# Four edits to a one-core transformer block: where the expert eviction stands, how far gathers run ahead, who norms behind the first experts, and when the second variance root is taken

## What was changed

Four edits, in six functions:

1. In the DVE loop of the experts, the eviction of entry k - 2 stands ahead of the add of entry k - 3. The load of the add's tile number stays ahead of both. In round NR = 23 the numbers for two adds are loaded, and both adds stand behind the eviction. The last add uses the fixed tile 15 and loads no number. There are three buffers `YS` instead of two.
2. Gather i waits for i - 3 transpositions instead of i - 7 (AHEAD = 4 instead of 8).
3. Behind the first layer's experts POOL norms chunks 2 and 3, once chunks 0 and 1 are normed, instead of DVE.
4. There ACT takes the second variance root ahead of the second square instead of behind it.

```diff
-NY = 2
+NY = 3
...
-AHEAD = 8
+AHEAD = 4
...
-            def add_own(i):
-                tau = dve.value_load(TAU[0:1, i:i + 1], min_val=0, max_val=NT - 1)
+            def tile_reg(i):
+                return dve.value_load(TAU[0:1, i:i + 1], min_val=0, max_val=NT - 1)
+
+            def add_own(i, tau):
+
                 dve.wait_ge(s["out"], i + 1)
                 at_least(dve, s["y"], i)
-                row = UV[:, bass.ds(tau * (2 * P) + P, P)]
+                row = YROW[NT - 1] if tau is None else UV[:, bass.ds(tau * (2 * P) + P, P)]
...
-                if k >= 3:
-                    add_own(k - 3)
+                if 3 <= k <= NR:
+                    tau = tile_reg(k - 3)
+                if k == NR:
+                    next_tau = tile_reg(k - 2)
                 if k >= 2:
                     evict(k - 2)
-            add_own(NR - 1)
+                if 3 <= k <= NR:
+                    add_own(k - 3, tau)
+                if k == NR:
+                    add_own(k - 2, next_tau)
+            add_own(NR - 1, None)
...
             square(0)
+            deviation(act, s, 4, NT, 2)
             square(1)
-            deviation(act, s, 4, NT, 2)
...
             scaled(0)
-            ln_hat(dve, s, X, False, 8, 12)
             scaled(1)
             mean_square(2)
-            ln_hat(dve, s, X, False, 12, NT)
             scaled(2)
...
         def b_pre_pool(pool, s):
+            pool.wait_ge(s["hat"], 8)
+            ln_hat(pool, s, X, False, 8, NT)
```

## The computation

```python
x = x + attn_a(_layernorm(x), ...)   # causal attention, one head of 128
x = x + ffn(_layernorm(x), ...)      # first layer
x = x + attn_b(_layernorm(x), ...)   # causal latent attention, 16 heads of 8, RMS norms of q and k
x = x + ffn(_layernorm(x), ...)      # second layer, the same weights

def ffn(x):
    hn = _layernorm(x, ln1_g, ln1_b)
    x = x + attention(hn) @ wo + bo              # 16 heads of 8, no mask
    hn2 = _layernorm(x, ln2_g, ln2_b).reshape(-1, h)
    idx = argmax(hn2 @ gate_w + gate_b)          # one of 8 experts for each token
    mid = relu(einsum('th,ehf->etf', hn2, w1) + b1[:, None, :])   # f = 512
    y = einsum('etf,efh->eth', mid, w2) + b2[:, None, :]
    return x + y[idx, arange(tokens)]
```

## The kernel as it stood

| What | us |
|---|---|
| Timed runs, median of 3 (lowest to highest) | 686.66 (685.08 to 688.59) |
| The profiled execution's own time | 691.15 |
| Its span | 689.4 |
| PE busy in the span | 590.4 (86%) |
| DVE busy | 489.0 (71%) |
| ACT busy | 391.4 (57%) |
| POOL busy | 216.0 (31%) |
| PE's busy tenths in the slices that begin at 224 and 620 us, two of 40 | 6 and 5 |

### One profiled run, no edit

The page is one execution under the profiler, slowest core; times in us unless marked ns, Lnnn a source line. Parts: engine busy times, 40 slices in busy tenths (PEclk is TensorE's granted clock), DMA queues, the critical chain, the costliest instruction groups (busy, mean ns, idle before and its releaser), DMA issues.

```text
span 689.4 us, 15329 instructions
## 1 busy us (share of the span) xinstructions
PE 590.4 (86%) x5153; PEld 398.7 (58%) x5157; DVE 489.0 (71%) x1214; ACT 391.4 (57%) x828; POOL 216.0 (31%) x372
## 2 busy tenths in 40 slices
PE   5989789999985699577689999888989999855995
PEld 3756245656545499455356556555546665453995
DVE  5576968888866377479756677687867888663675
ACT  2647057777761265227456677776777777611552
POOL 4902900000000625303434334454222321006244
PEclk9988789999996699879899999999999999966899
DMA  3175773344004210202763433535333640042101
GB/s 97 3 233 146 159 191 70 87 96 99 4 2 123 84 41 32 66 27 82 195 178 71 90 82 77 132 78 137 72 97 83 146 96 5 2 123 84 41 28 36
DMA packets 56469, 60.23 MB, mean 87 GB/s; under 512 B 10121, under 2 KB 48937, under 8 KB 53225
## 3 DMA queue, kind: packets, MB, share of 16 engines
q1 hardware_dynamic: 52968, 52.56, 31.1%
q0 software_dynamic: 2560, 6.30, 3.0%
q10 hardware_dynamic: 864, 0.39, 0.2%
HBM read 39.96 MB, written 18.87 MB: 85 GB/s over the span
## 4 chain that ended last, share of the span: by engine, by line
PE 58%; DVE 14%; issue 7%; ACT 7%; DMA 6%; DVEq 3%; POOL 3%; another core or an unknown queue 1%; SPq 1%; ACTq 0%; POOLq 0%
PE bank L790 13%; PE bank L757 10%; PE bank L728 8%; PE bank L806 3%; DMA QS<-MT 3%; PE bank L741 3%; PE bank L1338 2%; PE bank L315 2%; DMA KS<-k_parts 2%; PE bank L820 2%; ACT PR L886 2%; DVE PR L1459 2%; PE bank L1327 2%; PE bank L743 1%; PE bank L320 1%
## 5 line engine op out<-in xcount | busy, mean ns | idle before, releaser
L886 ACT ACTIVATE PR<-bank 128x512 f32<-128x512 f32 (+1 forms) x384 | 208.2, 562 | 108.4 <-PE bank L757 98.4
L962 DVE TENSOR_REDUCE MN<-bank 128x2 f32<-128x512 f32 x256 | 167.8, 687 | 46.1 <-PE bank L728 44.6
L757 PE MATMUL bank<-QS,KS 128*128 128x256 bf16 (+1 forms) x768 | 140.7, 266 | 14.0 <-ACT PR L886 10.1
L790 PE MATMUL bank<-PR,VP 128*32 128x256 f32 (+1 forms) x1536 | 116.6, 376 | 2.5 <-POOL PR L1047 1.8
L728 PE MATMUL bank<-KS,QS 126*128 126x256 bf16 x512 | 101.3, 280 | 5.6 <-DVE MN L962 5.2
L757 PEld LDWEIGHTS bank<-QS,KS 128*128 128x128 bf16 x768 | 69.9, 99 | 39.1 <-ACT PR L886 20.3
L949 DVE TENSOR_REDUCE MN<-bank 128x2 f32<-128x512 f32 (+1 forms) x96 | 64.3, 687 | 37.8 <-PE bank L743 37.1
L728 PEld LDWEIGHTS bank<-KS,QS 126*128 126x128 bf16 x512 | 43.0, 104 | 39.8 <-DVE MN L962 22.0
L1058 POOL COPY VP<-UV 128x64 f32<-128x64 f32 x64 | 15.0, 240 | 157.5 <-PE bank L790 157.5
L1327 PE MATMUL bank<-PR 128*128 128x128 f32 x368 | 53.6, 289 | 6.6 <-issue 6.2
L1338 PE MATMUL bank<-W,PR 128*128 x368 | 54.5, 293 | 4.6 <-issue 2.8
(11 more groups left out here) (279 smaller groups left out, 952.3 us busy)
## 6 DMA issues: line engine op xcount, KB each, us to landing
QS<-q_parts SPq DMA_DIRECT2D x66, 192.0 KB
KS<-k_parts SPq DMA_DIRECT2D x66, 192.0 KB
q_parts<-QP SPq DMA_DIRECT2D x24, 192.0 KB, 4.7
k_parts<-KP SPq DMA_DIRECT2D x10, 384.0 KB, 4.9
q_parts<-QP SPq DMA_DIRECT2D x24, 128.0 KB, 4.5
W<-in_w SPq DMA_DIRECT2D x1, 2048.0 KB, 12.7
hat_rows<-X SPq DMA_DIRECT2D x8, 256.0 KB, 3.3
hat_rows<-HAT SPq DMA_DIRECT2D x8, 256.0 KB, 3.7
```

The source lines that it names most:

```text
L757: last = pe.matmul(d, KS[:, bass.ds(slot_of(b) + n * S + kt * P, P)], QS[:, bass.ds(slot_of(b) + n * S + lo, S - lo)], start=True, stop=True)
L790: last = pe.matmul(bank[4 if q < 2 else 7][32 * j:32 * j + 32, lo:S], VP[:, (kt * H + h) * 32:(kt * H + h + 1) * 32], PR[:, (n % 8) * CH + ...
L886: act.activation(PR[:, (n % 8) * CH:(n % 8) * CH + w], bank[2 + n % 2][:, 0:w], ACT.Exp, scale=HEAD_SCALE).then_inc(s["exped"], 1)
L962: dve.tensor_reduce(out=o, in_=bank[n % 2][:, :].rearrange("p (t k) -> p t k", k=S), axis=AX_X, op=ALU.max, negate=True).then_inc(s["maxed ...
```

## On the chip

New time over old: 0.9847, so faster.

The changed kernel takes 676.7 us (median of 4 executions, 669.9 to 678.35) beside 686.53 for the kernel before: ratio 0.9847, 95% interval 0.9802 to 0.9892. A second series gave 675.81 beside 688.93, again 0.9847 (0.9798 to 0.9895). That is some 10 us gained, where 6.5 were forecast. Both times are inside the stated range of 675 to 687.5.

What follows compares the result with a forecast made beforehand. Bound: expert-loop starts, where unbroken gathers on POOL delay news between engines, 13.85 us lost in both layers. Timed: 686.66 - 5.0 (gathers) - 2.4 (behind first experts) + 0.9 (reordered eviction) = 680.2; range 675 to 687.5.

Steps and rivals of the forecast that it cites:

- 3.7 per layer: Start of each expert loop: loop resumes 5.0 us earlier, less 1.3 of PE work still to do; 7.4 in both layers.
- The 2.6 us: Start of the expert loops: after the last gather of the unbroken row, all engines go on some 2.6 us later.
- the discount to 68%: Expert loops' start: if profiling adds to the stalls, 9.36 of 13.85 us are in timed runs; 7.4 becomes 5.0.
- the 4.49 us: Whole kernel before: profiled execution 691.15 against timed median 686.66, 4.49 less, perhaps added by the profile to the stalls.
- Rival E: Expert loops' start: with fewer gathers open the stall goes altogether, 9.4 us instead of 5.0, so 675.8; chance 0.08.
- The forecast's own range: Whole kernel: 676 (7.4 and 4.1 gained) to 683.5 (2 us less from the stall, 1.5 less behind the experts).
- Rival B: Expert loops' start: the stall is not the gathers' and goes on; only other parts count, 685.2; chance 0.22.
- the code that comes late by itself: Expert loops' start: a late instruction block stalls all engines at the same code whatever the gathers do; 685.2.
- Rival C: POOL's wait before each paced gather: late news makes PE wait 2.25 us per four tiles, 698.7, slower; chance 0.12.
- My sentence on the first scatter: POOL in the expert loops: the first scatter comes some tiles later but catches up before the end; cost 0.

## Afterwards

### Why the prediction was right, and where its sizes were not

The ratios of all combinations that were run:

| | neither | behind alone | reordering alone | both |
|---|---|---|---|---|
| gathers eight ahead | 1 | 0.9982 | 1.0053 | 1.0013 |
| gathers four ahead | 0.9883 | 0.983 | not run | 0.9847 |

Differences of two of them, times 687 us, are the parts. By the ratios' intervals each is uncertain by 2.5 to 5 us.

*Gathers four ahead: right in the mechanism, twice too small.* Down the columns: 8.0, 10.4 and 11.4 us, mean 9.9, where 5.0 was forecast. The traces say the same: the two steps together are 24.1 to 25.7 us in the four kernels with eight ahead, and 13.1 to 14.4 in the four with four ahead, by their means 10.8 less.

Two working steps of that term failed. One was "3.7 per layer", that is 5.0 less 1.3 for PE's work that "still stands before it". The loop resumes with its third eviction 2.7 to 4.3 us after the last gather of the row began, with seven, eleven or sixteen in the row. In the changed kernel's second layer that is 7.95 + 3.0 = 10.95 us after the first gather; without any stall the third would come 6.97 + 2 x 1.98 = 10.93 after it. So nothing was left to subtract there. The traces of the kernel with sixteen ahead fit this: PE keeps its pace through the first eight gathers of the row, and the first pause of over 0.4 us that no wait explains ends 10.0 and 12.2 us after the first gather. A row of seven is over after some 8.9 us. The 2.6 us that the forecast put between the end of the row's last gather and the loop's going on are 3.5 us from that gather's start, inside the 2.7 to 4.3 measured.

The other step was the discount to 68%, for the case that the profile adds to these stalls. In all thirteen runs of other kernels the profiled execution is one of the timed ones. It stands between 8.4 us below and 5.1 above the median of the others, 1.3 below on average, so the 4.49 us lie within the spread of executions and are no sign that the profile costs time. And the timed parts, mean 9.9, are about as large as the traced 10.8.

With 9.9 in the place of 5.0 the sum would have been 686.66 - 9.9 - 2.4 + 0.9 = 675.3, against 675.81 and 676.7 measured. Rival E (675.8) came nearest in time; its argument against itself, that seven still follow unbroken, was true and mattered little: 0.2 to 2.0 us of stall are left per layer. The forecast's own range began at 676, so the two measured times lie at its very edge; that 675.81 is inside is owed to the wider range from 675 on, which took in E's 675.8.

*Rival B* is refuted by the leads: sixteen, eight and four give steps of 20, 12 and 7 us. With it falls the code that comes late by itself; the first layer with sixteen ahead, where no instruction queue moved a packet, rules out as well that the gathers held code up. *Rival C* did not come with four tiles ahead, as its price was put on the news of a paced run. With three and two it came at another place, where the last gather meets the scatters, at 0.5% and 1.4% over four tiles. My sentence on the first scatter, that it "stands behind the last gather on POOL" and costs 0, held for a lead of four by little (some 0.2 us for each of two steps, and 1.7 once).

*Behind the first experts: right by the traces.* Along the rows the part gives 1.2, 3.6 and 2.7 us, mean 2.5, forecast 2.4; none of the three is clear of its uncertainty alone. First square to first score is 27.29 to 28.45 us in the three traces of the old order (mean 27.9) and 24.48 to 27.07 in the ten of the new one with gathers (mean 25.5): 2.4 less. The single trace of after, with 24.70, was among the better ones. The two edits of this part were not run apart: the trace of after shows the root's 2.1 us directly (0.82 instead of 2.93), and that the norms on POOL give the other 0.3 is not shown.

*The reordered eviction: the trace as forecast, the time open.* From the last first-product eviction to the last scatter the second layer takes 4.40 to 4.47 us in the old order and 4.98 to 5.09 in the new one, the first 5.16 to 5.28 and 5.26 to 5.39 (without the three runs that changed the scatters' waits or the gathers' issuer): +0.6 and +0.1 instead of +0.45 twice, 0.7 instead of 0.9. The timed differences are 3.6, 2.1 and 1.2 us. All lie on the slower side, and none is explained by a stretch of a trace. Whether the part costs 0.7 us or 2 to 3 us is not settled, nor why.

No version that does the whole work beats the changed kernel by more than its uncertainty; the kernel without the reordering is, within that, as fast and simpler. The plain loads (0.9788) leave out the routing's permutation and are no version to use.

### What to carry to other kernels

Where one engine feeds the others by indirect transfers, look for rows of them without a pause, and for a wait elsewhere on an unnamed releaser that ends some 3 to 4 us after the row's last transfer began: pace the row by the consumer. Look also at the seam where one paced stream meets the next, since a lead that is too short at the start makes a row there; and read in the trace whether the pacing broke the row, since pairs that come due together join into one again. And compare stages between traces, not spans: the unchanged stretch ahead of the first expert loop took from 216.6 to 225.1 us.

### What was not expected of the hardware

- While POOL issues indirect transfers at 1.25 us each without a pause, the other engines get news of each other late, ACT by 12.74 us in a row of sixteen, and PE's own matmuls come up to 1.77 us apart. In the running loop three in a row cost 1.0 to 1.3 us, four 2.3 to 3.0, five 4.1 to 4.4; seven at the loop's start cost 0.2 to 2.0. Why the start bears a longer row is not shown. Plain loads of the same bytes on SP's queue cost nothing. The Trainium skill (DMA: Bandwidth & Descriptors, "SWDGE vs HWDGE vs iDMA") has it that for transfers from GpSimd a program on that engine writes the descriptors into rings in the on-chip memory, a path that transfers from SP's or ACT's queue never touch. The runs agree as far as they go: indirect transfers from POOL disturb (a step of 20.14 us with sixteen), plain loads from SP's queue do not (5.81). That the descriptor writes are what delays the news is not shown, and that section tells of no such delay to other engines.
- The late news ends 2.7 to 4.3 us after the start of the row's last transfer, with seven, eleven or sixteen in the row.
